# One stream for all sixteen expert and batch pairs, with the place broadcast in two halves and one last norm for both batches

## The diff under test

The loop over batches is gone: 16 runs, expert by expert with the two batches in turn, are written out as one straight stream. Both batches' tokens are copied in one block ahead of it, and four PSUM banks (4 to 7) hold the two sums. `ONEHOT` and `ONEHOT_T` exist twice and alternate by run. The row of places is broadcast in two halves through one bank (bank 0): the first half of run n+1 is issued in step n between gate and up (n+1) and scatter (n), the second half in step n+1 behind the hidden transposes; VectorE compares the first half, builds the `ONEHOT` of run n+2, and then compares the second half. The norms of both batches are one call behind the stream. ScalarE's part changes in bank numbers only and is left out below; what is removed is the loop shown in the listing above.

```diff
-            with nc.Fori(0, B) as b:
...
+            TOKk = [r[:, 0:NT * (D + NE)].rearrange("p (t n) -> p t n", n=D + NE)
+                    for r in (QKT[:, :, :].rearrange("p k s -> p (k s)"), XB[:, :, :].rearrange("p c n -> p (c n)"))]
+            ONEHOTk = [r[:, 0:4, :].rearrange("p a (c n) -> p (a c) n", n=P) for r in (COSL, COSL1)]
+            ONEHOT_Tk = [r[:, 4:8, :].rearrange("p a b -> p (a b)") for r in (COSL, COSL1)]
+            RUNS = B * NE
+            with nc.Block() as block:
+                @block.scalar
+                def _(act):
+                    for b in range(B):
+                        nc.scalar.activation(TOKk[b][:, :, 0:D], XTOK[:, b * NT:(b + 1) * NT, :], ACT.Copy)
+
+                @block.vector
+                def _(dve):
+                    for b in range(B):
+                        nc.vector.tensor_copy(TOKk[b][:, :, D:D + NE], AF[:, :, b * NE:(b + 1) * NE])
+                    nc.vector.memset(YT[:, 0:HALF], 0.0)
+            with nc.Block() as block:
+                @block.tensor
+                def _(pe):
+                    def places(n, h):
+                        row = n % B * NE + n // B
+                        nc.tensor.matmul(PS[:, 0, :], identb[0:B * NE, row:row + 1].to_broadcast([B * NE, P]),
+                                         RKB[:, h * HALF:(h + 1) * HALF], start=True, stop=True)\
+                            .then_inc(place_ps.sem, 1)
+
+                    def step(n):
+                        now, coming = 0 <= n, 0 <= n + 1 < RUNS
+                        if coming:
+                            pe.wait_ge(hot_in.sem, hot_in.take())
+                            for t in range(NT):
+                                mm = nc.tensor.matmul(PS[:, 1, 0:D + NE], ONEHOTk[(n + 1) % 2][:, t, :],
+                                                      TOKk[(n + 1) % B][:, t, :], start=t == 0, stop=t == NT - 1)
+                            mm.then_inc(ch_ps.sem, 1)
+                        if now:
+                            pe.wait_ge(hd_in.sem, hd_in.take())
+                            for k in range(2):
+                                tr = nc.tensor.transpose(PS[:, 3, k * P:(k + 1) * P],
+                                                         HD[:, k * P:(k + 1) * P], ident[:, :])
+                            tr.then_inc(ht_ps.sem, 1)
+                            pe.wait_ge(hott_in.sem, hott_in.take())
+                            places(n, 1)
+                        if coming:
+                            pe.wait_ge(ch_in.sem, ch_in.take())
+                            nc.tensor.transpose(PS[:, 1, 0:P], CHOSEN[(n + 1) % 2][:, 0:D], ident[:, :])\
+                                .then_inc(cht_ps.sem, 1)
+                        if now:
+                            e = n // B
+                            pe.wait_ge(ht_in.sem, ht_in.take())
+                            for k in range(2):
+                                mm = nc.tensor.matmul(PS[:, 3, 0:D], HTD[:, k * P:(k + 1) * P],
+                                                      WD[:, (e * 2 + k) * D:(e * 2 + k + 1) * D],
+                                                      start=k == 0, stop=k == 1)
+                            mm.then_inc(dn_ps.sem, 1)
+                        if coming:
+                            e = (n + 1) // B
+                            pe.wait_ge(cht_in.sem, cht_in.take())
+                            nc.tensor.matmul(PS[:, 2, :], CHOSEN_T, WGU[:, e * 2 * EI:(e + 1) * 2 * EI],
+                                             start=True, stop=True).then_inc(up_ps.sem, 1)
+                        if now:
+                            pe.wait_ge(hott_in.sem, hott_in.take())
+                        if coming:
+                            places(n + 1, 0)
+                        if now:
+                            pe.wait_ge(oe_in.sem, oe_in.take())
+                            for t in range(NT):
+                                mm = nc.tensor.matmul(bank_tiles(4 + 2 * (n % B), t),
+                                                      ONEHOT_Tk[n % 2][:, t * P:(t + 1) * P],
+                                                      OE, start=False, stop=False, skip_group_check=True)
+                            mm.then_inc(hott_used.sem, 1)
...
+
+                @block.vector
+                def _(dve):
+                    def transposed(n, h):
+                        dve.wait_ge(place_ps.sem, place_ps.take())
+                        nc.vector.tensor_scalar(ONEHOT_Tk[n % 2][:, h * HALF:(h + 1) * HALF], PS[:, 0, :], PLACE,
+                                                None, ALU.is_equal).then_inc(hott_in.sem, 1)
+
+                    def step(n):
+                        if 0 <= n:
+                            gate = D + n // B
+                            dve.wait_ge(sg_in.sem, sg_in.take())
+                            nc.vector.tensor_tensor(GSD, PS[:, 2, 0:EI], SGD, ALU.mult).then_inc(gs_in.sem, 1)
+                            dve.wait_ge(gs_in.sem, gs_in.take())
+                            nc.vector.scalar_tensor_tensor(HD, PS[:, 2, EI:2 * EI],
+                                                           CHOSEN[n % 2][:, gate:gate + 1], GSD,
+                                                           ALU.mult, ALU.mult).then_inc(hd_in.sem, 1)
+                            if n > 1:
                                 dve.wait_ge(hott_used.sem, hott_used.take())
-                norm(Part(tokens=lambda t: bank_tiles(6, t), residual=x_batch(b)))
+                            transposed(n, 0)
+                        m = n + 2
+                        if m < RUNS:
+                            if m > 1:
+                                dve.wait_ge(hot_used.sem, hot_used.take())
+                            row = m % B * NE + m // B
+                            nc.vector.tensor_tensor(ONEHOTk[m % 2], PLACES.unsqueeze(1).to_broadcast([P, NT, TOPK]),
+                                                    GT[:, :, row:row + 1].to_broadcast([P, NT, TOPK]),
+                                                    ALU.is_equal).then_inc(hot_in.sem, 1)
+                        if 0 <= n:
+                            transposed(n, 1)
+
+                    for n in range(-2, RUNS):
+                        step(n)
+                    dve.wait_ge(hott_used.sem, hott_used.take(2))
+                    dve.wait_ge(hot_used.sem, hot_used.take(2))
+                    for f in (sg_in, gs_in, hott_used, place_ps, hot_used):
+                        f.settle(dve)
+            norm(*[Part(tokens=lambda t, b=b: bank_tiles(4 + 2 * b, t), residual=x_batch(b)) for b in range(B)])
```

More of the change, by code:

```diff
@@ L1416, in mixed_layers_kernel @@
             XTOK = XT[:, :, :].rearrange("p b s -> p (b s)").rearrange("p (t n) -> p t n", n=D)
[L1417 to L1420, removed]
             PLACES = SINL[:, 0, 0:TOPK]
@@ L1562, in _ @@
                         f.settle(dve)
-            with nc.Fori(0, B) as b:
[L1567 to L1680, removed]
-                            if 0 <= n:
-                                dve.wait_ge(sg_in.sem, sg_in.take())
-                                nc.vector.tensor_tensor(GSD, PS[:, 4, 0:EI], SGD, ALU.mult)\
-                                    .then_inc(gs_in.sem, 1)
-                                dve.wait_ge(gs_in.sem, gs_in.take())
-                                nc.vector.scalar_tensor_tensor(HD, PS[:, 4, EI:2 * EI],
-                                                               CHOSEN[n % 2][:, bass.ds(D + expert(n, i), 1)],
-                                                               GSD,
-                                                               ALU.mult, ALU.mult).then_inc(hd_in.sem, 1)
-                                dve.wait_ge(hott_used.sem, hott_used.take())
-                                dve.wait_ge(place_ps.sem, place_ps.take())
-                                nc.vector.tensor_scalar(ONEHOT_T.rearrange("p (h s) -> p h s", h=NH),
-                                                        PS[:, 0:2, :], PLACE, None, ALU.is_equal)\
-                                    .then_inc(hott_in.sem, 1)
-                            if 0 <= n + 2 < NE:
-                                if n + 2 > 0:
-                                    dve.wait_ge(hot_used.sem, hot_used.take())
-                                col = GT[:, :, bass.ds(b * NE + expert(n + 2, i), 1)]
-                                nc.vector.tensor_tensor(ONEHOT,
-                                                        PLACES.unsqueeze(1).to_broadcast([P, NT, TOPK]),
-                                                        col.to_broadcast([P, NT, TOPK]), ALU.is_equal)\
-                                    .then_inc(hot_in.sem, 1)
-                        dve.sem_inc(hott_used.sem, 1)
-                        run(dve, step, [sg_in, gs_in, hott_used, place_ps, hot_used])
-                        dve.wait_ge(hott_used.sem, hott_used.take())
-                        dve.wait_ge(hot_used.sem, hot_used.take())
```

(53 more changed lines are left out.)

## The computation

```python
B, S, D, E, I, K = 2, 1024, 128, 8, 256, 128
logits = jnp.einsum('bsd,de->bse', x, gate_w)
affinity = jax.nn.softmax(logits, axis=-1)
gating, index = jax.lax.top_k(jnp.transpose(affinity, (0, 2, 1)), K)
x_sel = x[b_idx, index]
g = jnp.einsum('bekd,edi->beki', x_sel, Wg)
u = jnp.einsum('bekd,edi->beki', x_sel, Wu)
out = jnp.einsum('beki,eid->bekd', jax.nn.silu(g) * u, Wd)
x_out = jnp.zeros_like(x).at[b_idx, index].add(out * gating[..., None])
# outside: x = x + _layernorm(x_out of _layernorm(x))
```

## Where the time went without the edit

| what | value |
|---|---|
| measured, median of 3 | 2158.33 us (2157.93 to 2160.59) |
| the profiled execution, its own time | 2162.26 us |
| its span in the trace | 2160.5 us |
| PE, DVE, ACT, POOL busy, share of the span | 89%, 80%, 65%, 58% |
| granted TensorE clock, 2100 to 2140 us | 1.00 (mean of the execution 0.947) |
| copy of one batch's tokens, ScalarE, L1589 | 1056 ns each, x2 |
| zeros that open the sum, L1647 | 8 matrix passes, 1083 ns mean of one |
| zeros that close the sum, L1651 | 8 matrix passes, 593 ns mean of one; 1.88 us for the 4 of a batch |
| compare for `ONEHOT_T`, DVE, L1692 | 1281 ns, x16 |
| reduction over 512 columns elsewhere, DVE, L978 | 677 ns |
| places broadcast, L1618, two matmuls of 512 columns | 0.60 us |

### Profiler output for the unedited kernel

How to read it: one execution, slowest core, us unless ns; L and a number is a source line. 1 busy time by engine, 2 the same in 40 slices (tenths; PEclk the granted TensorE clock), 3 DMA queues, 4 the chain that set the end, 5 groups by cost and what they waited for, 6 DMA issues and landing times. The chain is left out here.

```text
span 2160.5 us, 79755 instructions
## 1 busy us (share of the span) xinstructions
PE 1924.8 (89%) x33532; PEld 1456.8 (67%) x33532; DVE 1724.4 (80%) x3945; ACT 1402.2 (65%) x5039; POOL 1245.5 (58%) x871
## 2 busy tenths in 40 slices
PE   4769999999999999999999999999999984572677
PEld 2348778687786876868868688686886852341455
DVE  5689889698796987969979699697996946887644
ACT  3159779597795976959869589596895942220222
POOL 2258768387683885848858488585783821120000
PEclk8879999999999999999999999999999997695799
DMA  3011112021120211202112021121210100001000
GB/s 112 0 43 43 29 52 56 21 78 31 48 57 22 76 36 44 58 22 76 39 38 58 25 75 41 36 58 28 68 43 16 44 16 13 1 3 58 0 0 20
DMA packets 88160, 85.63 MB, mean 40 GB/s; under 512 B 15360, under 2 KB 82944, under 8 KB 87168
## 3 DMA queue, kind: packets, MB, share of 16 engines
q1 hardware_dynamic: 87808, 80.62, 13.4%
HBM read 25.51 MB, written 1.05 MB: 12 GB/s over the span
## 5 line engine op out<-in xcount | busy, mean ns | idle before, releaser
L1050 POOL TENSOR_TENSOR RN<-N,minus_half 128x8 f32<-128x8 f32 x384 | 632.7, 1648 | 169.2 <-DVE N L978 169.2
L888 ACT ACTIVATE PB<-PS,NMX 128x64 f32<-128x64 f32 x1536 | 470.9, 336 | 30.3 <-DVE NMX L998 30.2
L647 PE MATMUL PS<-WQ,XS 128*128 128x256 f32 x1536 | 434.6, 406 | 7.6 <-SPq L591 6.0
L888 ACT ACTIVATION_READ_ACCUMULATOR PB<-PS,NMX 128x1 f32 x1536 | 347.4, 226 | 0.0
L647 PEld LDWEIGHTS PS<-WQ,XS 128*128 128x128 f32 x1536 | 261.3, 190 | 44.6 <-SPq L591 6.2
L1045 POOL TENSOR_TENSOR RR<-R 128x512 f32<-128x512 f32 x192 | 244.6, 1274 | 79.3 <-DVE QK L1008 79.3
L871 ACT ACTIVATE QKT<-PS 128x512 f32<-128x512 f32 x384 | 229.2, 597 | 86.4 <-PE PS L733 86.4
L1045 POOL TENSOR_TENSOR RR<-R1B,R2B 128x512 f32<-128x512 f32 x192 | 244.7, 1275 | 69.4 <-DVE QK L1008 69.4
L1008 DVE SCALAR_TENSOR_TENSOR QK<-RN,RR 128x512 f32<-128x512 f32 x384 | 261.9, 682 | 0.6 <-POOL RR L1045 0.6
L978 DVE TENSOR_REDUCE N<-SQ 128x8 f32<-128x512 f32 x384 | 259.9, 677 | 0.0
L854 ACT ACTIVATE SQ<-PS 128x512 f32<-128x512 f32 x384 | 236.4, 616 | 8.0 <-PE PS L647 7.7
(11 more groups left out here) (249 smaller groups left out, 3527.5 us busy)
## 6 DMA issues: line engine op xcount, KB each, us to landing
VS<-XB SPq DMA_DIRECT2D x384, 96.0 KB, 2.1
VS<-XB SPq DMA_DIRECT2D x288, 32.0 KB, 1.9
WQ<-in_wqkv SPq DMA_DIRECT2D x40, 192.0 KB, 2.6
WO<-in_wo SPq DMA_DIRECT2D x6, 512.0 KB, 4.2
XS<-XT SPq DMA_DIRECT2D x10, 256.0 KB, 3.3
XS<-XT SPq DMA_DIRECT2D x10, 255.8 KB, 4.2
BIG<-in_wgu SPq DMA_DIRECT2D x1, 2048.0 KB, 8.1
W<-in_w SPq DMA_DIRECT2D x6, 341.0 KB, 3.2
```

The source lines that it names most:

```text
L647: mm = nc.tensor.matmul(PQ[:, m % 2, j * 256:(j + 1) * 256], XSb[b][:, t0:t0 + P], WQ[:, pair * 384:pair * 384 + 256], start=True, stop=True)
L888: ex = nc.scalar.activation(PB[:, g % 2, u, :], SC[:, h, DH * t:DH * t + DH], ACT.Exp, bias=NMX[:, u:u + 1], accum_out=PSUMS[:, g % 2, u:u ...
L1050: nc.gpsimd.tensor_tensor(RN[:, g % 2, :], N2[:, g % 2, :], minus_half[:, :], ALU.pow)
```

## A guess before measuring

The prediction took the last stage's steady steps as bound by TensorE's back-to-back passes. Gains of 20.1 us less 9.6 us added left 10.5; less 3 us for longer steps, 7.5 us net: 2150.8 us, between 2147.0 and 2155.0.

## Measured

About level: a run takes 0.33% less time than it did.

The changed kernel takes 2152.88 us (median of 7, 2150.94 to 2156.26) where the kernel before takes 2160.75 us in the same comparison: a ratio of 0.9967 with a 95% interval of 0.9956 to 0.9977, about 7.1 us less (the two medians differ by 7.9 us). The profiled execution has a span of 2154.5 us against 2160.5 us; its own time, 2156.26 us, is the longest of the seven. Two executions differ by a few us upstream of the change too: the last stage begins 1.44 us later in the trace of after. So stages are compared from a common mark, the start of the second rank multiply (the one that writes `RKB`), to the end of the last residual add: 2014.44 to 2154.56, 140.12 us before, and 2015.88 to 2148.45, 132.57 us after, 7.55 us less.

What follows compares the result with a forecast made beforehand.

Steps and rivals of the forecast that it cites:

- The seam: Between batch 0's seventh scatter and batch 1's first: 31.6 us where two steady steps take 12.5, so 19.1 us gained.
- the shorter end: At the very end the down product no longer waits for the full compare: an estimated 1 us gained.
- The joint norm: Behind the stream: VectorE norms two batches where the last one alone took 6.6 us, adding 6.3 us.
- The second copy of tokens: Ahead of the stream: copying the other batch's tokens too adds 1.06 us.
- Opening zeros: Ahead of the stream: a second pair adds about 1.3 us, partly paid by a warmer clock for the gather behind.
- closing zeros: At the stream's end: the closing pair for the second batch adds 0.9 us.
- The step: Steady step: TensorE waits for VectorE's half compare behind the one-hot; about 6.5 us, charged 0.2 us for 15 steps, 3 us.
- the five times that it added up: Step estimate: one-hot start 2.42, one-hot 1.23, half compare 0.67, half places 0.25, scatter to next gather 2.10 us.
- The strongest way to the other side: Each step waits longer for the second compare: 0.8 us, 12 us in 15 steps, ending at 2160 us; no separate chance.

## Afterwards

### Why the prediction came out, and where its reasons were wrong

The prediction was 2150.8 us, 7.5 us less than before; measured were 2152.88 us and about 7.1 us less (ratio 0.9967, 0.9956 to 0.9977). In the traces the stage became 7.55 us shorter. The forecast time counted from 2158.33 us for the kernel before; from the 2160.75 us of this comparison the same gain would give 2153.3 us. The gain came out nearly as forecast, and in part by luck. A gain of about 1.5 us from straight code at the first entry had no term; the zeros and the longer steps cost about 2 us more than their terms; and the mechanism of the longer step was wrong.

**The main cause of the outcome.** The time fell because the loops were written out (5.67 us) and because the drain and refill of the pipeline between the batches is gone (6.47 us, net of the moved norm); the divided broadcast of the places gave 4.59 us back. Runs take the three parts one by one (stage from the same mark to the same mark, 140.12 us before):

| step | stage, us | difference |
|---|---|---|
| loops written out alone | 134.45 | -5.67 |
| batches joined too, with one last norm, broadcast undivided | 127.98 | -6.47 |
| broadcast divided, that is the changed kernel | 132.57 | +4.59 |

The times agree: the ratios to before, 0.9978, 0.9948 and 0.9967, make 4.8, 11.2 and 7.1 us less, against 5.67, 12.14 and 7.55 us in the stage. Each stage is read from one execution, and the clock's rise alone moves one by about 1 us. The middle kernel adds all runs into one pair of banks, so its output is wrong; that spares the banks that the undivided broadcast needs, and a real kernel with four banks of sums does not have them. The joining is seen from the other side too: with a barrier put back between the batches of the changed kernel, norm and copies left where they are, the stage took 139.64 us, 7.07 us more, and the ratio to before was 0.9996.

**The seam, 19.1 us.** Right. Between the scatter of batch 0's seventh expert and the first of batch 1 lay 31.59 us, and all but the two steps' worth of work in them is gone: from first scatter to last the stream fell from 111.07 to 94.42 us. That is 19.1 us for the seam and 1 us for the shorter end (estimated 1; the last two scatters stand 3.88 us apart instead of 4.82), less 3.45 us for longer steps. The seam's 19.1 us are no net gain, as the second batch's copy, zeros and norm come back elsewhere.

**The joint norm, +6.3 us.** Right: 12.56 us against 6.58 us, 6.0 us more. VectorE's work for two batches simply stands behind the end of TensorE's.

**The second copy of tokens, +1.06 us.** The term was right; what stood against it was missing. The entry, from the last ranking multiply to the first opening zeros, became 0.54 us shorter: 1.48 us less by straight code and 0.94 us more by the second copy. The prediction put the effect of straight code at nothing and gave no reason. In the loop every entry carried a table load of 1283 ns on ScalarE in front of the token copy, on the path; written out, the copy comes without it. With the loops written out and nothing else, the two entries were 1.48 and 1.73 us shorter, the steady step 6.15 instead of 6.24 us, and the stage 5.67 us shorter. The page "ScalarE: Activation LUTs" of the Trainium skill, section "What ACT_TABLE_LOAD costs", gives about 1283 ns for the load, and the trace agrees (1283 ns mean); it adds a drain of about 1380 ns for a switch of sets, which no run here isolates. The rest of the 5.67 us: 0.9 in the steady steps, 1.1 in the two fills between the first chosen tokens and the first scatter, 0.2 in the norms. The clock moved the two openings to opposite sides: the first was 1.07 us shorter (the clock rose 3.0 us behind its first pass instead of 5.2), the second 0.90 us longer (5.3 us instead of 3.5), so it makes only 0.2 us of the sum.

**Opening zeros +1.3 us, closing zeros +0.9 us.** Undersized: +2.0 and +1.7 us. The closing term was a slip: one batch's closing takes 1.88 us in four passes, and two batches' take 3.60 us. In the opening the clock stayed at 0.50 (1.2 GHz) for 5.7 us and nearly all of the eight passes fell under it.

**The step, +0.2 us each by VectorE.** The size was nearly right (6.47 us against 6.24; 3.45 us over 14 steps) and the reason wrong. The prediction let the one-hot wait for the gather, put half a compare behind it, and made TensorE wait for that. Its size was luck: the five times that it added up make 6.67 us and not about 6.5, which would have been 6.5 us in 15 steps in place of the 3 us charged, and a net gain of 4 us. It took the one-hot's start from the kernel before, where there is one buffer. The doubled `ONEHOT` lets VectorE start it beside the gather, so the second compare ends 3.46 us behind the gather's first weight load, and TensorE takes up the next half at 4.37. With a single `ONEHOT` the compare ended at 4.09 us and the step stayed at 6.47 us: neither the buffer nor VectorE sets it. What sets it is TensorE's own order. Half a broadcast costs 0.20 us a step behind the hidden transposes and 0.52 us between gate-and-up and scatter (two kernels, each with one half left out, both at 5.95 us a step). So the division costs 0.32 us, and straight code gives back 0.09: 6.24 - 0.09 + 0.32 = 6.47. Where the 0.52 us lie is shown: the first scatter pass follows gate and up by 1.27 us instead of 0.86, with its weights no longer loaded ahead, and from there to the next gather's first weight load it is 1.78 us instead of 1.67. Why this place costs more than the half's columns stays open. The 0.09 us of the straight code lie ahead of the down product: its first weight load follows that of the transpose before it by 0.15 us in a looped step and by 0.06 us in the one step of each batch that the kernel before already writes out. That the address of the down weights, there taken from a loop register, is the reason fits this and was not tried. It is not the sigmoid's table load: steps before with and without one were equally long (6.24 us).

**The strongest way to the other side,** handovers through the single bank at 0.8 us a step, did not come: VectorE was done 0.91 us before it was needed.

### What to carry to other kernels

Before pricing the joining of loops, price the loops: look for a table load at each entry in the trace, and compare a looped step with one that is already written out, since writing the loops out can pay nearly as much as the joining itself (here 5.67 against 6.47 us). When an operation is divided to save a bank, price each half where it will stand in TensorE's order, not by its columns: the same 512 columns cost 0.20 us in one place and 0.52 us in another. A sum that comes out right says little on its terms; check each against the trace of after.

### What the runs showed of the hardware that was not expected

- The clock rises at different times for the same instructions. With the same eight opening passes behind the same 2.91 us of idle time it rose to 1.00 about 5.7 us after the first of them in the changed kernel and 3.9 us after in the one with a single `ONEHOT`, which up to there differ only in VectorE's work (two one-hots against one). The page "TensorE: Matmul & The Clock Gate" of the Trainium skill, section "Part 1: The HAM clock gate", says the number of slow matmuls at a start differs from run to run of one kernel. These traces fit that, one run each of two kernels. It moves a single execution by about 1 us here.
- A pause that looks harmless costs twice. The barrier between the batches left TensorE nearly idle around 2079 to 2081 us; the clock fell at about 2082 us, some 1.1 us after it had resumed (2080.89), and stayed at 0.50 to about 2088.8 us, so 7.07 us were lost where the drained and refilled pipeline alone was priced at 5.2.
- The trace can name a releaser that had long been done: TensorE's half broadcast is put down to VectorE's compare in the kernel with one `ONEHOT` and to nothing in the steady steps of the changed kernel, and starts 4.37 us behind the gather in both.
